# A conditioned adapter: the upper bases in nine transfers, and a wait of VectorE taken out

**Profile.** The page is one execution under the profiler, slowest core; times in us unless marked ns, Lnnn a source line. Parts: engine busy times, 40 slices in busy tenths (PEclk is TensorE's granted clock), DMA queues, the critical chain, the costliest instruction groups (busy, mean ns, idle before and its releaser), DMA issues.

```text
span 241.4 us, 1832 instructions
## 1 busy us (share of the span) xinstructions
PE 188.5 (78%) x768; PEld 71.5 (30%) x768; DVE 101.9 (42%) x130; ACT 12.3 (5%) x17; POOL 0.2 (0%) x4
## 2 busy tenths in 40 slices
PE   0063946709489978799699999999959999997990
PEld 0010211202124322244143433333324443333650
DVE  1005225232250052400201123778766887777880
ACT  0000000000000002240033012000000000000000
POOL 0000000000000000000000000000000000000000
PEclk9998577795769999999999999999999999999996
DMA  7999999999999999999999999999999999999997
GB/s 272 434 434 434 434 434 434 432 434 434 410 459 434 391 426 413 427 441 456 391 434 432 432 429 425 426 418 442 424 432 432 423 429 429 437 432 419 429 418 313
DMA packets 6775, 101.89 MB, mean 422 GB/s; under 512 B 752, under 2 KB 880, under 8 KB 1648
## 3 DMA queue, kind: packets, MB, share of 16 engines
q1 hardware_dynamic: 5472, 93.85, 91.1%
q10 hardware_dynamic: 1296, 7.93, 7.9%
HBM read 85.00 MB, written 16.78 MB: 422 GB/s over the span
## 4 chain that ended last, share of the span: by engine, by line
DMA 50%; PE 46%; issue 1%; DVE 1%; SPq 1%
PE main_ps L232 20%; DMA x_sb<-wdd 19%; DMA ring<-wdd 12%; DMA x_sb<-x 11%; PE main_ps L220 10%; PE gen_ps L210 10%; DMA ring<-wdu 7%; PE gen_ps L199 6%; DVE x_sb L327 0%; DVE wu L320 0%; SPq L140 0%; SPq L149 0%; SPq L135 0%; SPq L128 0%
## 5 line engine op out<-in xcount | busy, mean ns | idle before, releaser
L292 DVE STREAM_TRANSPOSE turned<-gen_ps 128x512 f32<-128x512 f32 x32 | 22.9, 717 | 114.8 <-PE gen_ps L199 65.2
L199 PE MATMUL gen_ps<-x_sb,small_sb 128*32 128x512 f32 x224 | 39.9, 878 | 34.6 <-DMA x_sb<-wdd 34.6
L220 PE MATMUL main_ps<-x_sb,neck 128*128 128x512 f32 x128 | 57.3, 599 | 4.7 <-DMA x_sb<-x 4.7
L232 PE MATMUL main_ps<-neck,wu 128*128 128x512 f32 x128 | 58.9, 607 | 1.5 <-DVE wu L320 1.4
L327 DVE SCALAR_TENSOR_TENSOR x_sb<-main_ps,small_sb,x_sb 128x512 f32<-128x512 f32 x64 | 48.0, 751 | 11.1 <-PE main_ps L232 5.6
L232 PEld LDWEIGHTS main_ps<-neck,wu 128*128 128x128 f32 x128 | 30.0, 243 | 31.1 <-issue 19.8
L220 PEld LDWEIGHTS main_ps<-x_sb,neck 128*128 128x128 f32 x128 | 23.6, 190 | 38.9 <-issue 33.2
L210 PE MATMUL gen_ps<-ring,small_sb 128*32 128x512 f32 x256 | 30.8, 598 | 3.1 <-DMA ring<-wdu 3.1
L199 PEld LDWEIGHTS gen_ps<-x_sb,small_sb 128*32 128x32 f32 x224 | 10.0, 154 | 63.2 <-issue 63.2
L299 DVE SCALAR_TENSOR_TENSOR neck<-turned,base 128x512 f32<-128x512 f32 x16 | 16.4, 1023 | 0.5
L320 DVE SCALAR_TENSOR_TENSOR wu<-turned,base 128x512 f32<-128x512 f32 x16 | 14.2, 890 | 0.1
## 6 DMA issues: line engine op xcount, KB each, us to landing
ring<-wdu SPq DMA_DIRECT2D x16, 2048.0 KB, 15.4
x_sb<-wdd SPq DMA_DIRECT2D x7, 4096.0 KB, 24.2
x_sb<-x SPq DMA_DIRECT2D x2, 3072.0 KB, 28.9
x_sb<-x SPq DMA_DIRECT2D x4, 1536.0 KB, 34.2
out<-x_sb SPq DMA_DIRECT2D x2, 3072.0 KB, 11.9
out<-x_sb ACTq DMA_DIRECT2D x3, 1536.0 KB, 12.4
ring<-wdd SPq DMA_DIRECT2D x2, 2048.0 KB, 30.8
x_sb<-x SPq DMA_DIRECT2D x2, 2048.0 KB, 36.3
```

Of the source, the lines that this page charges most:

```text
L199: last = nc.tensor.matmul(gen_ps[p % 2][QUAD * j:QUAD * j + QUAD, :], cond_t[h], wdd_cols(p, h, j), start=(h == 0), stop=(h == 1))
L220: last = nc.tensor.matmul(main_ps[b % MAIN_BANKS][:, :], neck[:, b, k * NECK:(k + 1) * NECK], x_col(k, b), start=(k == 0), stop=(k == DCH ...
L232: nc.tensor.matmul(main_ps[(BATCH + u) % MAIN_BANKS][:, :], wu_of(c, b), neck[:, b, :], start=True, stop=True).then_inc(up_done, 1)
L292: nc.vector.transpose(turned[p % 2][:, :], gen_ps[p % 2][:, :]).then_inc(gen_turned, 1)
```

**Starting point.**

| what | value |
| --- | --- |
| median of 3 runs | 244.18 us (242.99 to 244.19) |
| the profiled execution | 242.9 us, its span 241.4 us |
| TensorE matmuls busy | 188.5 us (78%) |
| VectorE busy | 101.9 us (42%) |
| ScalarE busy | 12.3 us (5%) |
| DMA, mean over the span | 422 GB/s |
| chain that ended last | DMA 50%, PE 46% |

**Reference program.**

```python
dWd = ((h_lang @ Wdd.T + bdd) * 0.1).reshape(B, BN, D)   # B 16, BN 128, D 512
dWu = ((h_lang @ Wdu.T + bdu) * 0.1).reshape(B, D, BN)
Wd_b = Wd + dWd
Wu_b = Wu + dWu
down = jax.nn.relu(jnp.einsum('bld,bnd->bln', x, Wd_b) + bd)
up = jnp.einsum('bln,bdn->bld', down, Wu_b) + bu
return x + up
```

**Patch.** The transfer of the upper bases is split into nine transfers along the partitions, of 64, 14, 12, 10, 8, 8, 6, 4 and 2 partitions, issued one after the other from the same queue at the same point. VectorE waits for all nine. In `turn`, which serves both halves, the wait for the read of the same `turned` tile two steps earlier is taken out.

```diff
+UP_PARTS = [(0, 64), (64, 14), (78, 12), (90, 10), (100, 8), (108, 8), (116, 6), (122, 4), (126, 2)]
...
             def turn(p):
                 dve.wait_ge(generated, p + 1)
-                if p >= 2:
-
-                    dve.wait_ge(weights_ready, p - 1)
                 nc.vector.transpose(turned[p % 2][:, :], gen_ps[p % 2][:, :]).then_inc(gen_turned, 1)
...
             dve.wait_ge(weights_ready, PAIRS)
-            dve.wait_ge(up_bases_loaded, 16)
+            dve.wait_ge(up_bases_loaded, 16 * len(UP_PARTS))
             make_base(1)
...
             act.wait_ge(generated, PAIRS - 1)
-            act.dma_start(raw[:, 2:4, :], bases[1]).then_inc(up_bases_loaded, 16)
+            for first, n in UP_PARTS:
+                act.dma_start(raw[first:first + n, 2:4, :], bases[1, first:first + n]).then_inc(up_bases_loaded, 16)
```

**Effect.** The edit cost 1.5% of the run time.

The changed kernel takes 246.77 us (median of 6 runs, 246.1 to 249.46), the kernel before 243.59 us (median of 6 runs, 242.79 to 245.34). The ratio is 1.015 with a 95% interval of 1.0114 to 1.0186: slower by 1.5%. The profiled execution took 247.01 us, its span is 245.6 us. The medians are 3.2 us apart, the two profiled executions 4.1 us (247.01 against 242.9 us); what follows reads these two.

The account below looks back on a forecast made before the run. It took transfers to bound the kernel until 119.4 us, then mainly TensorE. It counted gains of 0.3 us for engine spread and 0.2 us for VectorE, yet forecast 243.7 us without showing the sum; range 242.2 to 245.0, 8 in 10.

Parts of the forecast that it names:

- the spread over the DMA engines: Upper-base packets over 16 engines: some get 12, others 4, where all had 8; 0.6 us either way, 0.3 us gain counted.
- The strongest way to the other side: Latest DMA engines get extra packets (0.6 us), each further transfer costs every engine 0.1 us: 245.6 us; chance of slower 0.12.
- 0.1 us of completion work: Estimated cost to every DMA engine of each of the eight more transfers, part of the 245.6 us slower case.
- 15 us of room: Base made at 101.59 us, first read at 118.06 us: the upper bases' load may be over 15 us later at no cost.
- The missing wait of VectorE: Waits taken from VectorE had long been met; removing them gives at most 0.2 us.
- lives on transfers until 119.4 us: Where the change acts, transfers end TensorE's wait until 119.4 us; then TensorE itself sets the pace, with one more transfer.

**Why the prediction was wrong.**

It forecast 243.7 us, no difference; the kernel takes 246.77 us against 243.59 us, outside the range of 242.2 to 245.0 us.

**Main cause.** A transfer of neighbouring partitions that are fewer than 128 slows its own packets and those beside it. From 95 to 110 us the DMA engines stay busy (share 1.02 over the stretch, before 1.03) and move 311 instead of 435 GB/s; the load of x that TensorE waits for lands 4.1 us later, and the end follows (4.1 us between the profiled executions, 3.2 us between the medians). It isn't the number of transfers: with eight transfers that each cover all 128 partitions and an eighth of the columns the kernel took 1.0002 (0.9981 to 1.0023) of the time before, and the rate stayed at 423 GB/s. It isn't the load of each engine: with eight transfers of 16 neighbouring partitions, eight packets for each engine as before, it took 1.0184 (1.0116 to 1.0251). It is which partitions a transfer names: with one transfer of 64 and eight of 8 neighbours it took 1.0175 (1.0125 to 1.0225), with the same eight on every fourth partition 1.0094 (1.0067 to 1.0121), and in the latter the rate came back to 414 to 455 GB/s while the eight were still arriving, with neighbours it stayed at 326 to 360 GB/s. In their profiled executions x landed only 0.7 us apart, so the rates and the times carry this comparison more than the landing does.

Why neighbours crowd was not seen directly, since the trace names neither an engine nor a way into SBUF for a packet. In all of these kernels a packet's rows in HBM change together with its partitions, so a crowd where the bases are read, and not where they are written, is not excluded; the same split with the rows laid out in another order in HBM would tell. The Trainium skill, page "SBUF — State Buffer", section "Door 1: The DMA port swizzle", has a rule that fits: groups of four neighbouring partitions share one of 16 ports, and partitions 0 to 63 reach only eight of them. The runs agree in that two transfers of 64 partitions already cost 2.4 us (245.73 against 243.33 us), with a dip to 287 GB/s. By the Trainium skill, page "DMA: Bandwidth & Descriptors", section "The descriptor swizzle", each engine writes one port in a transfer of 128 partitions. By that none would meet another there; no run here shows the ports themselves.

**The step that failed** is the one that priced the spread over the DMA engines. It supposed that a transfer of fewer than 16 partitions runs on only as many engines, so that some engines get 12 packets of the bases and others 4 instead of 8. It took every packet at the mean rate, 0.155 us for 4 KB, counted only how many each engine gets, and came to 0.6 us either way. The packets don't keep their price. The 4 KB packets of the bases went from 0.161 to 0.220 us, and, what the step left out altogether, the 12 KB packets of x that passed beside them from 0.466 to 0.664 us. With 277 of the latter that is 3.4 us over 16 engines, the larger part of the loss. The count fits: the 64 further small packets are as many as the eight short transfers have partitions, one for each engine used if a transfer of n partitions runs on n engines. How many packets each engine had isn't seen.

**The strongest way to the other side** in the prediction had slower packets nowhere either: 0.6 us for engines that end last and get the extra packets, and 0.1 us of completion work for each further transfer, 245.6 us. It came nearer in time, but not by what happened. The 0.1 us was worked out from no row, and no run shows it: eight transfers by columns measured about nothing (1.0002), and the 4-byte packets that each transfer adds take 0.009 us in the median.

**What held.** The prediction left the landing of the bases 15 us of room. They arrive 10.5 us later and that is off the path: the base is made at 112.06 us and first read at 121.34 us. Nine issues end on ScalarE's queue at 95.8 us (91.99 + 3.77), forecast 95.2, and delay nothing. The missing wait of VectorE was given at most 0.2 us: with one transfer and no wait the kernel took 0.999 of before (0.9965 to 1.0015). And it was right that this kernel lives on transfers until 119.4 us; that is why the delay of x went to the end undiminished, 4.1 us at 123.5 us and 4.0 us at the last sum.

**What to carry to other kernels.**

Read the busy share of the DMA engines and the GB/s together: a share near 1 with a falling rate (here 1.03 at 297 GB/s) meant that each packet took longer, and a price taken from the mean rate no longer held. Where the transfers set the pace, as here, a side load is best one transfer over all 128 partitions. If it must be cut, cut it by columns (1.0002 here), where it can land late: with 512 B packets the bases were complete at 138.34 instead of 101.44 us. Or take partitions that are not neighbours: the part of the load on every fourth one ran at the full rate here, though that kernel still lost 2.4 us, with a transfer of 64 neighbours in it. A small load is to be costed with what it does to the large one beside it: 0.5 MB of bases made x land 4.1 us later.

**What the runs showed that was not expected.**

- In the changed kernel the dip lasts as long as packets of the bases are in flight, from 95.8 to 110.9 us, for 0.5 MB that took some 5 us before (95.7 to 100.6 us).
- Issuing a transfer with a step of four partitions took ScalarE's queue 631 ns in the median (up to 1181), one of 8 neighbours 317 ns (up to 739).
- Packets of two queues take turns about one for one, whatever their size. In one transfer the 128 packets of 4 KB stood beside 120 packets of SyncE's loads, and by columns the 1024 packets of 512 B beside 1049. That is why the base, issued from 92 to 95 us, was made only at 138.34 us with 512 B packets, and at 101.44 us with 4 KB packets in one transfer.
- What TensorE's clock costs after a wait for a transfer differs between executions and does not follow the length of the wait. Once x had landed, the same 24 products took 10.57 us in the kernel before (a wait of 2.27 us) and in the changed one (3.11 us), 12.14 us with one transfer again (2.33 us) and 13.54 us by columns (2.86 us).
